# Seven flat tiles of 128 tokens instead of eight of 112, and the keys' square sums in split precision

**Profile.** One profiled execution on the slowest core, in us unless ns is written; L12 is line 12 of the kernel. 1 busy time (PEld: TensorE's weight loads), 2 busy tenths in 40 slices (PEclk: granted clock), 3 DMA queues, 4 the chain that ended last, 5 costly groups with the idle time before them and its releaser, 6 DMA issues.

```text
span 768.4 us, 12409 instructions
## 1 busy us (share of the span) xinstructions
PE 747.4 (97%) x4631; PEld 628.8 (82%) x4631; DVE 496.2 (65%) x788; ACT 381.8 (50%) x960; POOL 497.1 (65%) x408
## 2 busy tenths in 40 slices
PE   5999999999999999999999999999999999999998
PEld 4879887777778766778889898898898898898986
DVE  3678666768777789758736646548348357366463
ACT  4633677778787789556233424334134233334220
POOL 2764358788888767619397956947857668659500
PEclk9999999999999999999999999999999999999999
DMA  9821011011010111170012122031111111111102
GB/s 284 303 75 42 1 42 42 2 42 43 2 43 1 57 56 56 39 220 4 1 55 59 52 88 77 1 110 56 52 59 55 55 55 56 55 60 50 55 1 96
DMA packets 21531, 48.09 MB, mean 63 GB/s; under 512 B 2032, under 2 KB 3568, under 8 KB 20960
## 3 DMA queue, kind: packets, MB, share of 16 engines
q1 hardware_dynamic: 21472, 47.31, 18.4%
HBM read 43.61 MB, written 1.84 MB: 59 GB/s over the span
## 4 chain that ended last, share of the span: by engine, by line
PE 80%; DVE 10%; ACT 3%; SPq 2%; issue 2%; DMA 2%; DVEq 0%; ACTq 0%
PE ps L307 24%; PE ps L309 22%; PE ps L308 22%; PE ps L629 4%; PE ps L612 3%; PE ps L645 2%; DVE tmp L1590 2%; DMA wv_raw<-in_wvT 2%; DVE blk L1595 2%; ACT prob L981 1%; SPq L362 1%; DVE h_lo L1223 1%; DVE u L1590 1%; SPq L361 1%; DVE nmax L1407 0%
## 5 line engine op out<-in xcount | busy, mean ns | idle before, releaser
L1813 POOL TENSOR_TENSOR prob<-prob,prec 112x1028 f32<-112x1028 f32 x64 | 91.4, 1450 | 33.3 <-DVE prec L1412 32.5
L1915 POOL TENSOR_TENSOR w_res<-w_raw,w_hi 128x512 fp32r<-128x512 f32 x56 | 90.7, 1631 | 32.1 <-ACT w_hi L842 31.5
L981 ACT ACTIVATE prob<-ps,nmax 112x257 f32<-112x257 f32 (+1 forms) x256 | 103.3, 431 | 14.7 <-DVE nmax L1407 14.4
L307 PE MATMUL ps<-ed_hi,h_hi 128*128 128x512 f32 x224 | 88.0, 393 | 1.1 <-DVE h_lo L1223 0.9
L1606 DVE SCALAR_TENSOR_TENSOR acc<-ps,wtok,acc 128x512 f32<-128x512 f32 x56 | 41.7, 748 | 72.8 <-PE ps L309 72.7
L308 PE MATMUL ps<-ed_lo,h_hi 128*128 128x512 f32 x224 | 87.2, 390 | 0.0
L309 PE MATMUL ps<-ed_hi,h_lo 128*128 128x512 f32 x224 | 87.2, 389 | 0.0
L308 PE MATMUL ps<-t_lo,w_hi 128*128 128x448 f32 x224 | 82.0, 366 | 0.0
L307 PE MATMUL ps<-t_hi,w_hi 128*128 128x448 f32 x224 | 81.9, 365 | 0.0
L1824 POOL TENSOR_TENSOR ed_lo<-ed_raw,ed_hi 128x512 fp32r<-128x512 f32 x32 | 40.8, 1306 | 53.4 <-ACT ed_hi L842 53.4
L1173 ACT ACTIVATE blk<-blk 128x896 f32<-128x896 f32 x28 | 26.7, 954 | 90.7 <-DVE blk L1590 90.7
(11 more groups left out here) (286 smaller groups left out, 2044.8 us busy)
## 6 DMA issues: line engine op xcount, KB each, us to landing
ed_raw<-in_wd SPq DMA_DIRECT2D x8, 1024.0 KB, 5.4
w_raw<-in_wg SPq DMA_DIRECT2D x7, 1024.0 KB, 5.5
w_raw<-in_wu SPq DMA_DIRECT2D x7, 1024.0 KB, 5.5
ctx_raw<-in_ctxT SPq DMA_DIRECT2D x8, 768.0 KB, 4.6
txt_raw<-in_ctx_txt SPq DMA_DIRECT2D x2, 944.0 KB, 6.8
X<-in_x SPq DMA_DIRECT2D x1, 1792.0 KB, 14.6
out<-acc SPq DMA_DIRECT2D x7, 256.0 KB, 2.0
wk_raw<-in_wkT SPq DMA_DIRECT2D x2, 512.0 KB, 5.4
```

What stands on the lines that cost most here:

```text
L307: pe.matmul(o, wh, xh, start=first, stop=False)
L981: act.activation(prob[g][:, r, k0:k1], ps[0:S, r, k0:k1], ACT.Exp, bias=nmax[:, g, r, kind:kind + 1], accum_out=psums[:, g, r, kind:kind + ...
L1813: pool.tensor_tensor(p, p, prec[:, g, :, kind:kind + 1].to_broadcast([S, R, k1 - k0]), ALU.mult)\
L1915: pool.tensor_tensor(results[u][i], sources[u][i], f(w_hi[u][i][:]), ALU.subtract).then_inc(w_lo_done[u], 1)
```

**Starting point.**

- median time, range of 3 runs: 770.7 us, 770.65 to 771.72
- the profiled execution's own time: 770.44 us
- its span: 768.4 us
- TensorE matmul busy: 747.4 us, 97%
- VectorE busy: 496.2 us, 65%
- ScalarE busy: 381.8 us, 50%
- GpSimd busy: 497.1 us, 65%
- granted TensorE clock: 1.00

**Task.**

```python
x = x + attn(layernorm(x))                 # the mask leaves each query a plain mean over the 112 tokens
x = x + xattn(layernorm(x), ctx)           # 16 heads of 32; 257 image keys and 118 text keys, two softmaxes
x = x + ffn(layernorm(x))                  # 8 experts, each silu(x@Wg) * (x@Wu) @ Wd, mixed by a router

def rms_norm(x, w, eps=1e-6):              # on q, on the text keys and on the image keys
    return x * rsqrt(mean(x * x, axis=-1) + eps) * w
def xattn(x, ctx):
    q = rms_norm(x @ q_w.T + q_b, norm_q_w)
    k_img, k_txt = rms_norm(ctx_img @ k_img_w.T + b), rms_norm(ctx_txt @ k_w.T + b)
    out = attention(q, k_txt, v_txt) + attention(q, k_img, v_img)
    return out @ o_w.T + o_b
```

**Modification.** x, its norms, the transposes and the Wo projection go by seven tiles of 128 tokens, taken flat over the batches; queries and keys stay by batch. A transposed tile that straddles the two halves of the queries is copied out in two pieces (`PIECES`). The projection of a tile waits for the last batch that it holds (`last_batch`). The copies of x into the output's layout become seven instead of one for each overlap of the two tilings. The keys' sums of squares are split into a high part on ScalarE and a remainder on GpSimd, and multiplied by the ones in two rounded matmuls of all 376 keys. In the list of steps the units of keys stand ahead of those of values.

```diff
-UNITS += [(u, 0) for u in ("k0", "k1", "k2", "k3", "v0", "v1", "s", "v2")] + [("vl",)]
+UNITS += [(u, 0) for u in ("k0", "k1", "k2", "k3", "v0", "v1", "v2")] + [("vl",), ("s", 0)]
...
-STEPS = [((u, b), (v, b)) for b in range(2, B - 1) for u, v in (("k0", "k1"), ("v0", "k2"), ("v1", "k3"), ("v2", "s"))]
-STEPS += [((u, B - 1), (v, B - 1)) for u, v in (("k0", "k1"), ("k2", "k3"), ("v0", "s"), ("v1", "v2"))]
-STEPS += [(None, ("o", 0)), (None, ("o", 1))] + [(("t2", b - 2), ("o", b)) for b in range(2, 7)] + [(("t2", 5), None)]
+STEPS = [((u, b), (v, b)) for b in range(2, B - 1) for u, v in (("k0", "k1"), ("k2", "v0"), ("k3", "v1"), ("v2", "s"))]
+STEPS += [((u, B - 1), (v, B - 1)) for u, v in (("k0", "k1"), ("k2", "k3"), ("v0", "v1"), ("s", "v2"))]
+STEPS += [(None, ("o", 0)), (None, ("o", 1))] + [(("t2", j - 2), ("o", j)) for j in range(2, NT - 1)]
+STEPS += [(("t2", NT - 3), None), (("t2", NT - 2), None)]
...
-UNITS += [("pv", N - 1), ("t2", 6), ("o", 7), ("lg", 0), ("t2", 7), ("lg", 1), ("tl",)]
+UNITS += [("pv", N - 1), ("o", NT - 1), ("lg", 0), ("t2", NT - 1), ("lg", 1), ("tl",)]
...
+PIECES = [(0, 0, P, 0), (1, 0, P, P), (2, 0, P, 2 * P), (3, 0, HALF - 3 * P, 3 * P)]
+PIECES += [(3, HALF - 3 * P, P, 0)] + [(j, 0, P, j * P - HALF) for j in range(4, NT)]
+def last_batch(j):
+    return (P * j + P - 1) // S
...
-        X = at("X", A6, [S, B, D])
+        X = at("X", A6, [P, NT, D])
...
             def square_sums(b):
                 o = begin(("s", b))
-                pe.wait_ge(k_sum, b + 1)
-                pe.wait_ge(txt_sum, 1 + max(0, b - TB + 1))
-                pe.matmul(ps[:, o, 0:IMGP], ones[:, :], ksum[:, :], start=True, stop=True)
-                pe.matmul(ps[:, o, IMGP:KEYS], ones[:, :], KXS[:, b, :], start=True, stop=True).then_inc(fill_mm, 1)
+                pe.wait_ge(ks_lo_done, 2 * b + 2)
+                pe.matmul(ps[:, o, 0:KEYS], ones[:, :], ks_hi[:, :], start=True, stop=False)
+                pe.matmul(ps[:, o, 0:KEYS], ones[:, :], ks_lo[:, :], start=False, stop=True).then_inc(fill_mm, 1)
...
-            for b in range(B):
-                rows = slice(HD * (b % 4), HD * (b % 4) + HD)
-                pe.matmul(ps[rows, 0, :], rmask[:, b, :], X[:, b, :], start=(b < 4), stop=(b >= 4))
+            for j in range(NT):
+                rows = slice(HD * (j % 4), HD * (j % 4) + HD)
+                pe.matmul(ps[rows, 0, :], rmask[:, j, :], X[:, j, :], start=(j < 4), stop=(j + 4 >= NT))
...
             pv(N - 1)
             first_product(0, 0, 0, True)
-            turn_x2(6)
             first_product(0, 0, 1, True)
-            project_out(7)
+            project_out(NT - 1)
             logits(0)
             first_product(0, 0, 2, False)
-            turn_x2(7)
+            turn_x2(NT - 1)
...
+            def text_sums_split(b):                      # ScalarE
+                act.wait_ge(txt_sum, 1 + max(0, b - TB + 1))
+                if b:
+                    act.wait_ge(k_refined, b)
+                hi(ks_hi[:, IMGP:KEYS], KXS[:, b, :]).then_inc(ks_hi_done, 1)
+            def image_sums_split(b):
+                act.wait_ge(k_sum, b + 1)
+                hi(ks_hi[:, 0:IMGP], ksum[:]).then_inc(ks_hi_done, 1)
...
             def split_o(b):
-                until_read(act, ("pv", 4 * b + 3))
+                until_read(act, ("pv", 4 * last_batch(b) + 3))
...
                 turned(n, 0)                             # ScalarE, in a step
                 turned(n, 1)
+                if g == 2 and b < B - 2:
+                    text_sums_split(b + 2)
+                if g == 3 and b < B - 3:
+                    image_sums_split(b + 2)
...
+            def text_sums_rest(b):                       # GpSimd
+                if b:
+                    pool.wait_ge(k_refined, b)
+                pool.wait_ge(ks_hi_done, 2 * b + 1)
+                pool.tensor_tensor(ks_lo[:, IMGP:KEYS], KXS[:, b, :], f(ks_hi[:, IMGP:KEYS]), ALU.subtract).then_inc(ks_lo_done, 1)
+            def image_sums_rest(b):
+                pool.wait_ge(ks_hi_done, 2 * b + 2)
+                pool.tensor_tensor(ks_lo[:, 0:IMGP], ksum[:], f(ks_hi[:, 0:IMGP]), ALU.subtract).then_inc(ks_lo_done, 1)
...
                 if m == 0:                               # GpSimd, in a step
                     o_rest(0)
+                if g == 2 and b < B - 2:
+                    text_sums_rest(b + 2)
+                if g == 3 and b < B - 3:
+                    image_sums_rest(b + 2)
                 if n + 1 < N:
                     normalise(n + 1)
```

More of the change, by code:

```diff
@@ L122, in decoder @@
         ident = at("ident", 0, [P, P])
-        ones = at("ones", 512, [P, P])
+        ones = at("ones", 512, [P, P], F32R)
         col = at("col", 1024, [P, NCOLS])
@@ L128, in decoder @@
         itemp = at("itemp", 1376, [P, 1])
-        stats = at("stats", 1536, [S, B, 6])
-        mv = at("mv", 1728, [S, B, 2])
-        lnx, lnr0, lna, rstd = (at(n, 1792 + 32 * i, [S, B]) for i, n in enumerate(("lnx", "lnr0", "lna", "rstd")))
+        stats = at("stats", 1536, [P, NT, 6])
+        mv = at("mv", 1728, [P, NT, 2])
+        lnx, lnr0, lna, rstd = (at(n, 1792 + 32 * i, [P, NT]) for i, n in enumerate(("lnx", "lnr0", "lna", "rstd")))
         meanT = at("meanT", 1952, [P, C, B])
@@ L146, in decoder @@
         kx, kr0, ka = (at(n, A1 + 20992 + 1504 * i, [P, KEYS]) for i, n in enumerate(("kx", "kr0", "ka")))
+        ks_lo, ks_hi = (at(n, A1 + 20992 + 1504 * i, [P, KEYS], F32R) for i, n in enumerate(("ks_lo", "ks_hi")))
         A2 = A1 + 25504
@@ L177, in decoder @@
         o4_lo = at("o4_lo", A2 + 14080, [P, D], F32R)
-        eye = at("eye", A5, [S, B, HD])
-        rmask = at("rmask", A5 + 1024, [S, B, HD])
+        eye = at("eye", A5, [P, NT, HD])
+        rmask = at("rmask", A5 + 1024, [P, NT, HD])
         vrep = at("vrep", A5 + 2048, [P, G, HD])
         txsq = at("txsq", A2 + 16128, [P, TB, TXT])
-        ob_sb = at("ob_sb", 2496, [S, D])
+        ob_sb = at("ob_sb", 2496, [P, D])
         wq_hi, wq_lo, wq_raw = zip(pair("wq0", A4 + 6016, [P, C - 1, D]), pair("wq1", A7 + 73728, [P, 1, D]))
         xt1_hi, xt1_lo = (at(f"xt1_{n}", A4 + 18304 + 7168 * i, [P, C, HALF], F32R) for i, n in enumerate(("hi", "lo")))
-        xn1 = [at(f"xn1_{i}", A4 + 2048 * i, [S, D]) for i in range(2)]
+        xn1 = [at(f"xn1_{i}", A4 + 2048 * i, [P, D]) for i in range(2)]
         qsq, qsum = ([at(f"{n}{h}", o + 1792 * i, [P, HALF]) for h, o in enumerate((A2 + 12032, A7 + 73728))]
@@ L198, in decoder @@
         xt_hi, xt_lo = (at(f"xt_{n}", A7 + 16384 + 14336 * i, [P, C, NTOK], F32R) for i, n in enumerate(("hi", "lo")))
-        ot_hi, ot_lo, _ = zip(*(pair(f"ot{i}", A7 + 45056 + 3584 * i, [P, C, S]) for i in range(2)))
-        xn2 = [at(f"xn2_{i}", A7 + 52224 + 2048 * i, [S, D]) for i in range(2)]
+        ot_hi, ot_lo, _ = zip(*(pair(f"ot{i}", A7 + 45056 + 4096 * i, [P, C, P]) for i in range(2)))
+        xn2 = [at(f"xn2_{i}", A7 + o, [P, D]) for i, o in enumerate((53248, 75264))]
         wr_hi, wr_lo, _ = pair("wr", A7 + 72704, [P, C, WRP])
@@ L278, in decoder @@
             sem(n) for n in ("o4_hi_done", "o4_lo_done", "broadcast_mm", "x1_done", "ln1_var", "ln1_root"))
-        k_sum, k_root_done, k_fin = (sem(n) for n in ("k_sum", "k_root_done", "k_fin"))
+        k_sum, ks_hi_done, ks_lo_done, k_root_done, k_refined, k_fin = (
+            sem(n) for n in ("k_sum", "ks_hi_done", "ks_lo_done", "k_root_done", "k_refined", "k_fin"))
         wq_hi_done, wq_lo_done, xn1_done, xt1_hi_done, xt1_lo_done, t1_mm, q_sum, q_root_done, q_fin = (
@@ L345, in h_count @@
             return (8 + 4 * (e - 1) if e else 0) + n
-        n_acc = 1 + sum(1 for i in range(1, NTOK) if i % S == 0 or i % P == 0)
         block = ctx.enter_context(nc.Block())
@@ L407, in _ @@
             sp.wait_ge(fill_mm, AT["pv", N - 1] + 1)
[L408 to L418, removed]
+            for j in range(NT):
+                until_read(sp, ("o", j))
+                sp.dma_start(acc[:, j, :], X[:, j, :]).then_inc(d_acc, 16)
+            sp.wait_ge(d_acc, 16 * NT)
+            sp.wait_ge(xn2_done, NT)
             load_w(1, 0)
@@ L483, in square_sums, with broadcast @@
                 o = begin(("s", b))
-                pe.wait_ge(k_sum, b + 1)
-                pe.wait_ge(txt_sum, 1 + max(0, b - TB + 1))
-                pe.matmul(ps[:, o, 0:IMGP], ones[:, :], ksum[:, :], start=True, stop=True)
-                pe.matmul(ps[:, o, IMGP:KEYS], ones[:, :], KXS[:, b, :], start=True, stop=True).then_inc(fill_mm, 1)
[L489 to L493, removed]
+                pe.wait_ge(ks_lo_done, 2 * b + 2)
+                pe.matmul(ps[:, o, 0:KEYS], ones[:, :], ks_hi[:, :], start=True, stop=False)
+                pe.matmul(ps[:, o, 0:KEYS], ones[:, :], ks_lo[:, :], start=False, stop=True).then_inc(fill_mm, 1)
+            def broadcast(j):
+                if j >= 4:
+                    pe.wait_ge(x1_done, j - 3)
+                rows = sel[:].rearrange("p b s -> p (b s)")[:, j * P:(j + 1) * P]
```

(162 more changed lines are left out.)

36 lines of the change are left out of this document (17 added, 19 removed).

**After the run.** Run time went up by 0.85%.

The changed kernel took 777.25 us (median of 4 runs, 777.06 to 777.77) against 770.9 us before (median of 4 runs): 1.0085 times as long, 95% interval 1.0073 to 1.0097. The forecast was 764.7 us. The profiled execution has a span of 775.8 us, 7.4 us more than before.

What follows compares the result with a forecast made beforehand. TensorE's busy time was taken to bound the kernel: 2.8 us (Wo projection), 0.5 (broadcast) and 2.5 to 4 (keys' square sums) saved, 5.7 to 7.3 in all, about 0.5 lost to waits, giving 764.7 us, range 761.0 to 768.7.

Steps and rivals of the forecast that it cites:

- TensorE sets the end, so count its time: Whole kernel: TensorE, busy for 97% of the span, sets the end; work removed from it saves 5.7 to 7.3 us.
- The new splits mostly hide in GpSimd's slack: Ahead of the softmax scaling: sixteen ScalarE splits and GpSimd remainders mostly hide, as GpSimd idled 1.45 us there.
- strongest way to the other side: Splits couple GpSimd to ScalarE ahead of the scaling; 16 at about 0.5 us beyond slack give 773 us; slower: 0.05.
- The earlier keys help to hide it: In the attention steps: keys come a unit earlier, so most of the added splits and remainders should hide; no separate size.
- In the last steps one wait falls out and others come: Last attention steps: the 1.4 us wait for normalised tokens goes, lost cover brings waits; they cancel, about 0.5 us lost.
- the forecast's terms without the square sums: On TensorE: one Wo projection saves 2.8 us, one broadcast pair 0.5; new waits in the last steps lose about 0.5.

**Why the prediction was wrong.**

The kernel took 777.25 us, 12.6 more than forecast. The main cause, 5.4 us, is the split of the keys' square sums into a high part on ScalarE and a remainder on GpSimd: the remainder stands in GpSimd's queue ahead of the softmax scaling and makes it late. Nearly as much, 5.1 us, lies in the last steps of attention, where TensorE waits for a normalised tile. With the split undone (one plain float32 product each for the image and the text keys: plain sums) and VectorE's sums for that tile moved ahead, the kernel took 766.78 us.

**TensorE sets the end, so count its time.** The work did go: the forecast took 5.7 to 7.3 us off, and TensorE's busy time fell by 4.2 us although part of it ran at half clock. For the keys' square sums both sizes were too small and the difference came out by luck: the prediction took 0.65 us for a unit before, read off the first of the eight, and 0.34 after; in the loop they are 0.93 and 0.58. Over all eight the saving is 2.7 us, within the forecast 2.5 to 4. But a busy share of 97% only says that the others had been early so far. It was no proof that they had room.

**The new splits mostly hide in GpSimd's slack: this is the step that failed, and the main cause.** The prediction read 1.45 us of idle time ahead of one scaling on GpSimd and took it for the slack of all. That row is of a batch's first step. The remainders stand in the third and fourth steps, where GpSimd went from the last squares straight into the scaling already in the kernel before, without a gap. There a remainder, and its wait for ScalarE's split, delays the scaling (by 1.2 us in the step around 153 us, where all else that it needs was there), and TensorE's transposes after it: five waits, 5.1 us. With the split of the sums undone alone the kernel took 771.89 us against 777.25, 5.4 us less, though the plain sums cost TensorE more. With the image keys' remainder alone left out it took 773.28 us, and those waits fell to 0.4 us. The prediction's strongest way to the other side, 773 us, had the mechanism; it counted sixteen delays of 0.5 us where five of 0.4 to 1.4 came, and held a slower kernel to be 5% likely.

**The earlier keys help to hide it.** They do come earlier and it does help a little: with plain sums the new order of units was 1.1 us faster than the old (771.89 against 772.95 us). The split used it up: around 153 us, the scaling began 3.1 us ahead of TensorE's product of the step before it in the kernel before, 5.4 us with plain sums and the new order, and 1.3 us with the split.

**In the last steps one wait falls out and others come: put at 0.5 us lost.** This was the second miss. The wait of 1.4 us did fall out. But the projection that was removed stood in step 30, ahead of the wait for tile 5's normalised tokens in step 31, and that wait grew from 0.57 to 4.30 us. Counted from step 29's product, TensorE came to the tile 1.4 us earlier, as it had less to do, and the tile came 2.4 us later, as VectorE made the parts of other tiles (differences of a transposed tile's pieces, for later products) ahead of its norm, with the flat tiles in step 29 too. The prediction named the first and had nothing for the second. The loss took back what the flat tiles gave: with the split undone, seven tiles and eight cost the same (ratio 1.0004, 0.9995 to 1.0014). With the norm's sums moved ahead on VectorE as well, the kernel took 766.78 us, 4.2 us below the kernel before; the forecast's terms without the square sums make 2.8. Moving the refinement ahead too gave 769.66 us: then a PSUM bank came free late instead. What the removed projection cost by itself stays open, as no run gave TensorE other work in its place.

**The clock did not enter the prediction.** It was 1.00 throughout the kernel before. After, it fell to half behind the waits at 213 to 216 us and at 324 to 328 us, which is up to 5.1 us of full clock in a difference of 7.4 between the profiled spans. With the split undone the first of the two falls did not come. So a wait costs its length and, where the clock falls behind it, more on top: up to 3.4 us of full clock behind the wait of 4.3, and as much behind the wait of 2.3 in the changed kernel with only the norm's sums moved ahead.

**What to carry to other kernels.**

An engine that is busy for 97% hides how near the others are behind it. Before work is moved from it to another engine, read that engine's timeline in the very step where the work will stand, not in a neighbour. Where an operation goes from one queue to another and back, count the waits of both ends in the queue ahead of what follows. Work taken from the bottleneck also goes from its place in the order: ask what it hid there, and whether the chain that it hid grows by the same change. Where TensorE must wait, a short wait may be had for less than a long one that brings the clock down with it.

**What the runs showed of the hardware.**

An elementwise operation on VectorE took many times its length while GpSimd ran one. In the changed kernel the 128x256 subtraction of two SBUF tiles took 2.97 us at 321.81, while GpSimd made remainders (319.48 to 324.49), and 0.42 us at 331.53, with GpSimd idle. Beside the same GpSimd work the 128x256 subtraction that has one operand in PSUM took 0.41 us. Even a 128x1 operation with both operands in SBUF took 1.20 us beside GpSimd's remainders in place of 0.16, in the kernel with plain sums and the whole norm moved ahead. The Trainium skill, "Trainium Architecture — The Big Picture", section "What this means for kernel authors", says that on the engines' side of SBUF only the port pair of VectorE and GpSimd contends, and that it is held as an exclusive lock. The lock agrees with these durations; that no other pair of engines contends is shown by no run here.
